# First FFN matmul and GELU of a fused attention + ternary-FFN layer: from two 2048-column halves to four 1024-column quarters per token tile

## The chip, the cores and the metric

One Trainium2 chip, all 8 of its cores. Each core runs the same program on its own half of the queries of one batch element (even or odd tokens). The metric is the time of one execution on the device in microseconds (us), that of the slowest core.

## What is computed

The input is 4 x 4096 tokens of width 1024. One post-norm layer: causal attention with 16 heads of 64, residual, layer norm, then an FFN made of two "bit-linear" layers, residual, layer norm. The FFN is what the change touches:

```python
def act_quant_fake(x):
    scale = 127.0 / jnp.clip(jnp.max(jnp.abs(x), axis=-1, keepdims=True), EPS, None)
    return jnp.clip(jnp.round(x * scale), -128.0, 127.0) / scale
def weight_quant_fake(w):
    scale = 1.0 / jnp.clip(jnp.mean(jnp.abs(w)), EPS, None)
    return jnp.clip(jnp.round(w * scale), -1.0, 1.0) / scale
def bitlinear(x, w, b):      # forward value
    return jnp.einsum('btd,hd->bth', act_quant_fake(x), weight_quant_fake(w)) + b
h = layernorm(x, ln1_w, ln1_b)
h = bitlinear(h, w1, b1)            # 1024 -> 4096
h = jax.nn.gelu(h, approximate=False)
h = layernorm(h, ln2_w, ln2_b)      # mean and variance over 4096
out = bitlinear(h, w2, b2)          # 4096 -> 1024
```

Note that the second layer norm and the second activation scale each need the whole row of 4096 before anything of it can be quantised: the sums of GELU and of its square are gathered while the GELU runs.

## The kernel before

The program is a list of steps. Each step names its engine, what it reads and writes, and an assumed duration. `Sched.reorder` (line 49) takes all steps as a graph and lays them out by list scheduling: at each point the engine that can start first takes, of its steps whose inputs are ready by the assumed durations, the one with the longest path to the end. `emit` then writes each engine's steps in that order, with semaphore waits for what a step depends on. So an engine executes strictly in the written order, and a step that waits blocks all steps behind it on that engine. A wait is always for a whole step, not for one instruction inside it.

Work is staged: K and V projection, attention in blocks of 512 queries, reading and ternarising w1 and w2, and then the FFN over NTIL = 16 tiles of 128 tokens. In the FFN w1 is resident in the big buffer `kvx`. Of w2, 8 of 32 chunks (128 x 1024) are resident and 24 are streamed anew for each tile from the DRAM tensor `w2spill` through six slots, by DMAs issued from POOL (line 411), each load of a slot once the matmuls on its old content are done.

Even tiles use one set of buffers (`par` = 0) and odd tiles another (`par` = 1). Hidden values of an even tile lie in `h2b`, those of an odd tile in a part of `kvx`, and by that the two can be told apart in the rows. PSUM has eight banks: `ps0` to `ps3` (each 128 x 512 f32) for the first matmul, `ps4` and `ps5` for the second, `pt0` and `pt1` for transposes. In the order of the program a tile goes through

- front (lines 1070 to 1199): x1 squared (L1082), its layer norm (L1104, L1109, L1119 on ACT; L1124 to L1134 on DVE), quantising (L1156, L1162 on ACT; L1167, L1174, L1181 on DVE), transposes (L1190, PE) and their copy to `q1t` (L1197, DVE)
- mm1 (`emit_ffn_mm1`, L1207 eight matmuls, L1212 one for the bias): for one half (2048 of the 4096 hidden columns) four steps, each 8 + 1 matmuls into one of the banks `ps0` to `ps3`. The second half writes the same four banks.
- gelu (`emit_ffn_gelu`): for one half one ACT step of four GELU instructions of 512 columns (L1230), with their sums, then DVE adds the four sums (L1245), and one ACT step squares 2048 columns (L1252) for the sum of squares
- tail (`emit_ffn_tail`): statistics (L1283 to L1302 on DVE, Ln and Exp L1307, L1312 on ACT, L1317 on DVE), normalising in four quarters (L1326 on ACT, L1334, L1340 on DVE), the maximum (L1346 four times, L1355), the scale (L1363 to L1381; L1372 is the value that ACT waits for), quantising in four quarters (L1389, L1396 on ACT; L1402, L1409 on DVE), transposes (L1425, PE), their copy to `q2t` (L1433, DVE), matmuls with w2 (L1450), bias (L1462, L1464), and then residual and last layer norm (L1471 to L1526)

Tile ti + 1's front and first mm1 half are emitted ahead of tile ti's tail, but it is the scheduler that decides the order on each engine. ACT needs a table load of its own whenever it goes from GELU to Ln/Exp or back (ACT_TABLE_LOAD in the rows); squares and scalings need none.

## Time and profile before

| what | us |
|---|---|
| median of 2 runs | 2856.97 (2856.73 to 2857.22) |
| the profiled execution | 2840.94 |
| its span, slowest core (core 5) | 2839.2 |
| spans of the 8 cores | 2812.5 to 2839.2 |
| PE busy (matmul) | 1827.8 |
| ACT busy | 1396.7 |
| DVE busy | 964.4 |
| POOL busy | 255.2 |

The rows further down come from the profiled execution. Its own time is 1.7 us above the span of its slowest core (2840.94 against 2839.2) and 16 us under the median of the runs. Busy times are sums over the whole program. No engine is busy all the time: which of them counts is seen only stage by stage, from who waits for whom.

### The profile page before, as it was taken

To read this page: it belongs to the slowest core of one execution; us is meant where nothing else is said; L and a number is where in the kernel's file an instruction comes from. 1 tells how busy PE (TensorE), PEld (TensorE's weight loads), DVE (VectorE), ACT (ScalarE), POOL (GpSimd) and SP (SyncE) were. 2 spreads that over 40 slices of the span, in tenths; PEclk is the share of its full clock that TensorE was granted. 3 is DMA by queue.
4 is the path that set the end of the run, shared out by engine and by line. 5 is a ranking of instruction groups with operands and counts; after the bars stand their busy time and mean duration, and the time that the engine had idled before them with its cause. 6 is when DMAs were issued, how large, how long until landed. Compare 5 with 4: busy or idle time off the path is not lost.

```text
span 2839.2 us, 31614 instructions; the slowest of 8 cores (2812.5 to 2839.2 us)
## 1 busy us (share of the span) xinstructions
PE 1827.8 (64%) x9412; PEld 690.6 (24%) x9412; DVE 964.4 (34%) x2239; ACT 1396.7 (49%) x2583; POOL 255.2 (9%) x454
## 2 busy tenths in 40 slices
PE   2999958787667675876771222465757566565756
PEld 1444422222221121222221112122222122222222
DVE  0111100000311113113245564274545555564544
ACT  0222217888478883674431223355364545554453
POOL 0000010000000000000000012030303121121303
PEclk9877769999866797888665555687878787887879
DMA  8112050000183301000104243241505142332415
GB/s 134 28 18 30 1 89 1 1 1 1 27 250 125 119 1 29 16 1 15 31 15 156 99 182 128 59 153 41 185 17 176 66 135 89 104 112 81 162 35 167
DMA packets 63004, 218.69 MB, mean 77 GB/s; under 512 B 12660, under 2 KB 12660, under 8 KB 60533
## 3 DMA queue, kind: packets, MB, share of 16 engines
q0 software_dynamic: 43040, 132.68, 17.0%
q1 hardware_dynamic: 16918, 67.21, 6.9%
q10 hardware_dynamic: 2880, 16.78, 1.7%
q8 instruction: 81, 1.33, 0.2%
q14 instruction: 85, 0.70, 0.1%
HBM read 227.64 MB, written 14.68 MB: 85 GB/s over the span
## 4 chain that ended last, share of the span: by engine, by line
PE 36%; ACT 19%; DVE 17%; issue 16%; DMA 11%; POOL 1%; DVEq 1%; ACTq 0%; SPq 0%; POOLq 0%
PE ps L463 10%; ACT ptb L607 6%; PE ps L1207 5%; PE ps L626 4%; PE ps L585 4%; DMA kvx<-w2spill 3%; PE ps L638 3%; PE ps L676 3%; ACT ptb L604 3%; DVE cvx L1346 2%; DMA wstA<-w 2%; DVE ternb L932 2%; DVE bbuf L1402 2%; PE ps L562 2%; ACT h2b L1230 2%
## 5 line engine op out<-in xcount | busy, mean ns | idle before, releaser
L604 ACT ACTIVATE ptb<-ps 128x512 bf16<-128x512 f32 (+7 forms) x640 | 338.0, 528 | 137.0 <-PE ps L642 102.1
L607 ACT ACTIVATE ptb<-ps 128x512 bf16<-128x512 f32 (+7 forms) x640 | 336.5, 526 | 0.0
L1207 PE MATMUL ps<-kvx,q1t 128*128 128x512 bf16 x1024 | 272.7, 414 | 94.8 <-DVE cvals L1368 79.5
L585 PE MATMUL ps<-QT,kvx 64*128 64x512 bf16 (+7 forms) x640 | 246.5, 385 | 130.7 <-ACT ptb L607 120.3
L463 PE MATMUL ps<-xT,qkvw_sb 128*128 128x512 bf16 x1024 | 281.5, 438 | 6.4 <-DVE xT L453 5.9
L626 PE MATMUL ps<-ptb,onescb 128*64 128x512 bf16 (+7 forms) x640 | 259.8, 406 | 21.0 <-DVE ptb L618 10.0
L1450 PE MATMUL ps<-kvx,q2t 128*128 128x512 bf16 x768 | 225.9, 427 | 73.2 <-DMA kvx<-w2spill 40.1
L638 PE MATMUL ps<-ptb,kvx 128*64 128x512 bf16 (+7 forms) x640 | 253.4, 396 | 26.7 <-DVE attnT L662 26.7
L630 PE MATMUL ps<-ptb,onescb 128*64 128x512 bf16 (+7 forms) x640 | 266.1, 416 | 0.0
L642 PE MATMUL ps<-ptb,kvx 128*64 128x512 bf16 (+7 forms) x640 | 254.6, 398 | 0.0
L588 PE MATMUL ps<-QT,kvx 64*128 64x512 bf16 (+7 forms) x640 | 253.4, 396 | 0.0
L615 DVE TENSOR_TENSOR ptb<-ptb,dmaskb 128x64 bf16<-128x64 bf16 x256 | 49.1, 192 | 597.4 <-ACT ptb L607 595.4
L949 PE MATMUL pt<-identb,ternb 128*128 128x128 bf16 x512 | 64.1, 307 | 203.3 <-ACT kvx L992 129.5
L585 PEld LDWEIGHTS ps<-QT,kvx 64*128 64x128 bf16 x640 | 60.5, 95 | 410.7 <-issue 407.9
L1207 PEld LDWEIGHTS ps<-kvx,q1t 128*128 128x128 bf16 x1024 | 97.6, 104 | 238.9 <-issue 160.6
L411 POOL DMA_DIRECT2D kvx<-w2spill x256 | 138.3, 541 | 90.1 <-PE ps L1450 52.9
L463 PEld LDWEIGHTS ps<-xT,qkvw_sb 128*128 128x128 bf16 x1024 | 108.7, 109 | 147.7 <-issue 130.5
L411 POOL DMA_DIRECT2D wsbuf<-w2spill x128 | 69.4, 543 | 750.5 <-PE ps L1450 738.5
L1450 PE MATMUL ps<-wsbuf,q2t 128*128 128x512 bf16 x256 | 80.4, 421 | 81.0 <-DMA wsbuf<-w2spill 29.7
L992 ACT ACTIVATE kvx<-pt 128x128 bf16<-128x128 bf16 x160 | 44.2, 277 | 165.3 <-DVE kvx L988 165.1
L1450 PEld LDWEIGHTS ps<-kvx,q2t 128*128 128x128 bf16 x768 | 70.0, 105 | 219.1 <-issue 184.1
L504 DVE COPY kvx<-pt 128x512 bf16<-128x512 bf16 x64 | 27.2, 424 | 265.1 <-PE pt L495 265.1
(168 smaller groups left out, 2758.9 us busy)
## 6 DMA issues: line engine op xcount, KB each, us to landing
kvx<-w2spill POOLq DMA_DIRECT2D x256, 256.0 KB, 4.1
wsbuf<-w2spill POOLq DMA_DIRECT2D x128, 256.0 KB, 3.9
wstA<-w SPq DMA_DIRECT2D x32, 512.0 KB, 4.9
wstA<-w SPq DMA_DIRECT2D x8, 2048.0 KB, 8.6
...
```

The source lines that it names most:

```text
L411: return eng.dma_start(dst, src)
L463: r = eng.matmul(ps[bk][:, 0:512], qkvw_sb[:, ec * 3 * E + typ * E + p * 128: ec * 3 * E + typ * E + (p + 1) * 128], xT1[:, ec * 512:(ec + ...
L585: eng.matmul(ps[sA][:, noff:512], kt_ap(kb, p, 0, 64), QT[0:64, p * 512 + noff:(p + 1) * 512], start=True, stop=True, tile_position=(0, 0))
L588: return eng.matmul(ps[sB][:, noff:512], kt_ap(kb, p, 64, 128), QT[64:128, p * 512 + noff:(p + 1) * 512], start=True, stop=True, tile_posi ...
L604: eng.activation(ptb[:, ptA + noff: ptA + 512], ps[sA][:, noff:512], AF.Exp, bias=cSH, scale=c0125)
L607: return eng.activation(ptb[:, ptB + noff: ptB + 512], ps[sB][:, noff:512], AF.Exp, bias=cSH, scale=c0125)
L626: eng.matmul(ps[5][0:64, noff:512], onesc[:, :], ptb[:, ptA + noff: ptA + 512], start=(kb == 0), stop=(kb == nkb - 1), tile_position=(0, 0 ...
L630: return eng.matmul(ps[5][64:128, noff:512], onesc[:, :], ptb[:, ptB + noff: ptB + 512], start=(kb == 0), stop=(kb == nkb - 1), tile_posit ...
L638: eng.matmul(ps[4][0:64, noff:512], v_ap(kb, 2 * p), ptb[:, ptA + noff: ptA + 512], start=(kb == 0), stop=(kb == nkb - 1), tile_position=( ...
L642: return eng.matmul(ps[4][64:128, noff:512], v_ap(kb, 2 * p + 1), ptb[:, ptB + noff: ptB + 512], start=(kb == 0), stop=(kb == nkb - 1), ti ...
L1207: eng.matmul(ps[nn][:, 0:512], q1t[:, pq + k * 128: pq + (k + 1) * 128], w1t_ap(k, hf * 2048 + nn * 512, hf * 2048 + nn * 512 + 512), star ...
L1450: r = eng.matmul(ps[4 + nn][:, 0:512], q2t[:, gb * 1024 + k * 128: gb * 1024 + (k + 1) * 128], rhs_ap(nn * 512, (nn + 1) * 512), start=(cc ...
```

## The change

A tile's 4096 hidden columns are now handled in four quarters of 1024, in mm1 and in gelu. A quarter `qx` has two mm1 steps, into banks `ps0`, `ps1` if it is even and `ps2`, `ps3` if it is odd, one ACT step with two GELU instructions, and one ACT step that squares 1024 columns. Only the odd quarters have the DVE steps behind them: the sum of four GELU sums (as before) and a new addition of two sums of squares. The matmuls, their shapes and the number of GELU instructions stay as they were. All line numbers behind line 1200 shift by a few: L1207 becomes L1210, L1212 L1214, L1230 L1233, L1245 L1259, L1252 L1246, and from L1283 on 12 is added.

```diff
-    def emit_ffn_mm1(ti, hf):
+    def emit_ffn_mm1(ti, qx):
         C = _tile_ctx(ti)
         pq, QN = C["pq"], C["QN"]
-        for nn in range(4):
-            def fmm1(eng, hf=hf, nn=nn, pq=pq):
+        bp = (qx % 2) * 2
+        for nn in range(2):
+            pn = bp + nn
+            def fmm1(eng, qx=qx, nn=nn, pq=pq, pn=pn):
+                c0 = qx * 1024 + nn * 512
                 for k in range(EC):
-                    eng.matmul(ps[nn][:, 0:512],
+                    eng.matmul(ps[pn][:, 0:512],
                                q1t[:, pq + k * 128: pq + (k + 1) * 128],
-                               w1t_ap(k, hf * 2048 + nn * 512,
-                                      hf * 2048 + nn * 512 + 512),
+                               w1t_ap(k, c0, c0 + 512),
                                start=(k == 0), stop=False)
...
             sd.step("tensor", fmm1,
-                    reads=[QN, "w1t", "onesrb", "b1crow", f"ps{nn}"],
-                    writes=[f"ps{nn}"], name=f"f{ti}mm1_{hf}_{nn}", dur=2.3)
+                    reads=[QN, "w1t", "onesrb", "b1crow", f"ps{pn}"],
+                    writes=[f"ps{pn}"], name=f"f{ti}mm1_{qx}_{nn}", dur=2.3)
...
-            for nn in range(4):
+            for nn in range(2):
                 r = eng.activation(
-                    h2(hf * 2048 + nn * 512,  hf * 2048 + nn * 512 + 512),
-                    ps[nn][:, 0:512], AF.Gelu, bias=f32(0.0),
+                    h2(qx * 1024 + nn * 512,  qx * 1024 + nn * 512 + 512),
+                    ps[bp + nn][:, 0:512], AF.Gelu, bias=f32(0.0),
...
         sd.step("scalar", fgel,
-                reads=[f"ps{nn2}" for nn2 in range(4)] +
-                      ["cv12", HNq[2 * hf], HNq[2 * hf + 1]] +
-                      [f"gco{gco + nn}" for nn in range(4)],
...
-                name=f"f{ti}gel{hf}", dur=1.9, table="gelu")
...
+                reads=[f"ps{bp}", f"ps{bp + 1}", "cv12", HNq[qx]] +
+                      [f"gco{gco + nn}" for nn in range(2)],
+                writes=[HNq[qx]] + [f"gco{gco + nn}" for nn in range(2)],
+                name=f"f{ti}gel{qx}", dur=1.0, table="gelu")
...
+            return eng.activation(abuf[:, pp + (qx % 2) * 1024:
+                                       pp + (qx % 2) * 1024 + 1024],
+                                  h2(qx * 1024, (qx + 1) * 1024),
                                   AF.Square, bias=f32(0.0), scale=f32(1.0),
-                                  accum_out=cvals[:, dstq:dstq + 1])
...
+        if qx % 2 == 1:
...
+            def f2q(eng, dstq=dstq, dstq2=dstq2):
+                return eng.tensor_add(cvals[:, dstq:dstq + 1],
+                                      cvx[:, dstq2 - 1:dstq2],
+                                      cvx[:, dstq2:dstq2 + 1])
...
     emit_ffn_front(0)
-    emit_ffn_mm1(0, 0)
-    emit_ffn_gelu(0, 0)
-    emit_ffn_mm1(0, 1)
-    emit_ffn_gelu(0, 1)
+    for qx in range(4):
+        emit_ffn_mm1(0, qx)
+        emit_ffn_gelu(0, qx)
     for ti in range(NTIL):
         if ti + 1 < NTIL:
             emit_ffn_front(ti + 1)
...
         emit_ffn_tail(ti)
         if ti + 1 < NTIL:
             emit_ffn_gelu(ti + 1, 0)
-            emit_ffn_mm1(ti + 1, 1)
-            emit_ffn_gelu(ti + 1, 1)
+            for qx in range(1, 4):
+                emit_ffn_mm1(ti + 1, qx)
+                emit_ffn_gelu(ti + 1, qx)
```

The scheduler lays the steps out anew. From tile 2 on the order repeats with each pair of an even and an odd tile. Four places of a pair matter below, one of them in words.

ACT, from the even tile's first GELU on (the values in `h2b` are the even tile's; L1493 and L1516, L1521 are the last layer norm of the tile two steps back, L1082 to L1119 the front of the odd tile). Before:

```order
L1230 ACTIVATE h2b,cvx<-ps,cvals 128x512 x4
L1252 ACTIVATE abuf,cvals<-h2b 128x2048
L1493 ACTIVATE abuf,cvals<-rbuf 128x1024
L1082 ACTIVATE abuf,cvals<-kvx 128x1024
L1516 ACTIVATE cvals<-cvals 128x1
L1521 ACTIVATE cvals<-cvals 128x1
L1104 ACTIVATE cvals<-cvals 128x1
L1109 ACTIVATE cvals<-cvals 128x1
L1119 ACTIVATE abuf<-kvx,cvals 128x1024
L1156 ACTIVATE ubuf<-abuf,cvals 128x1024
L1230 ACTIVATE h2b,cvx<-ps,cvals 128x512 x4
L1252 ACTIVATE abuf,cvals<-h2b 128x2048
```

The change, from the second quarter's GELU on:

```order
L1233 ACTIVATE h2b,cvx<-ps,cvals 128x512 x2
L1246 ACTIVATE abuf,cvx<-h2b 128x1024
L1505 ACTIVATE abuf,cvals<-rbuf 128x1024
L1082 ACTIVATE abuf,cvals<-kvx 128x1024
L1528 ACTIVATE cvals<-cvals 128x1
L1533 ACTIVATE cvals<-cvals 128x1
L1104 ACTIVATE cvals<-cvals 128x1
L1109 ACTIVATE cvals<-cvals 128x1
L1233 ACTIVATE h2b,cvx<-ps,cvals 128x512 x2
L1246 ACTIVATE abuf,cvx<-h2b 128x1024
L1119 ACTIVATE abuf<-kvx,cvals 128x1024
L1233 ACTIVATE h2b,cvx<-ps,cvals 128x512 x2
```

Quarters 2 and 3 stand on either side of the odd tile's L1119, where the second half stood behind L1156. Behind the last row shown come its square (L1246), then L1156 and L1162.

ACT again, where the even tile's quantising ends and the odd tile's GELU begins (values in `kvx`). Before:

```order
L1389 ACTIVATE ubuf<-h2b,cvals 128x1024 x2
L1396 ACTIVATE abuf<-ubuf 128x1024 x2
L1230 ACTIVATE kvx,cvx<-ps,cvals 128x512 x4
L1252 ACTIVATE abuf,cvals<-kvx 128x2048
L1230 ACTIVATE kvx,cvx<-ps,cvals 128x512 x4
L1252 ACTIVATE abuf,cvals<-kvx 128x2048
L1307 ACTIVATE cvals<-cvals 128x1
```

The change:

```order
L1401 ACTIVATE ubuf<-h2b,cvals 128x1024 x2
L1408 ACTIVATE abuf<-ubuf 128x1024
L1233 ACTIVATE kvx,cvx<-ps,cvals 128x512 x2
L1408 ACTIVATE abuf<-ubuf 128x1024
L1246 ACTIVATE abuf,cvx<-kvx 128x1024
L1233 ACTIVATE kvx,cvx<-ps,cvals 128x512 x2
L1246 ACTIVATE abuf,cvx<-kvx 128x1024
L1233 ACTIVATE kvx,cvx<-ps,cvals 128x512 x2
L1246 ACTIVATE abuf,cvx<-kvx 128x1024
L1233 ACTIVATE kvx,cvx<-ps,cvals 128x512 x2
L1246 ACTIVATE abuf,cvx<-kvx 128x1024
L1319 ACTIVATE cvals<-cvals 128x1
```

The odd tile's first GELU quarter now stands ahead of the even tile's last L1408 (L1396 before).

PE, behind the odd tile's first four mm1 groups, from the transposes of the even tile's first quantised quarter on (L1425, now L1437). Before:

```order
L1425 MATMUL pt<-identb,h2b 128x128 x8
L1450 MATMUL ps<-wsbuf,q2t 128x512 x2
L1207 MATMUL ps<-kvx,q1t 128x512 x8
L1212 MATMUL ps<-b1c,onesrb 128x512
L1207 MATMUL ps<-kvx,q1t 128x512 x8
```

The change:

```order
L1437 MATMUL pt<-identb,h2b 128x128 x8
L1210 MATMUL ps<-kvx,q1t 128x512 x8
L1214 MATMUL ps<-b1c,onesrb 128x512
L1462 MATMUL ps<-wsbuf,q2t 128x512 x4
L1210 MATMUL ps<-kvx,q1t 128x512 x8
L1214 MATMUL ps<-b1c,onesrb 128x512
L1210 MATMUL ps<-kvx,q1t 128x512 x8
```

One mm1 group of the odd tile comes ahead of the first matmuls with w2, three behind it; before, all four stood behind.

On DVE the copy of the odd tile's transposes to `q1t` (L1197), which its mm1 waits for, stood between the two first steps that lead from the even tile's maximum to its scale (behind L1363, ahead of L1368 and L1372, the value that ACT waits for); it now stands behind the scale. And DVE around the odd tile's statistics (L1433 copies of the even tile's transposes to `q2t`, for its matmuls with w2). Before:

```order
L1433 COPY q2t<-pt 128x1024
L1245 TENSOR_REDUCE cvals<-cvx 128x1 x2
L1433 COPY q2t<-pt 128x1024
L1283 TENSOR_TENSOR cvals<-cvals 128x1
L1284 TENSOR_TENSOR cvals<-cvals 128x1
L1290 TENSOR_SCALAR cvals<-cvals 128x1
L1292 TENSOR_SCALAR cvals<-cvals 128x1
L1297 TENSOR_TENSOR cvals<-cvals 128x1
L1302 TENSOR_TENSOR cvals<-cvals 128x1
```

The change:

```order
L1259 TENSOR_REDUCE cvals<-cvx 128x1
L1267 TENSOR_TENSOR cvals<-cvx 128x1
L1295 TENSOR_TENSOR cvals<-cvals 128x1
L1296 TENSOR_TENSOR cvals<-cvals 128x1
L1302 TENSOR_SCALAR cvals<-cvals 128x1
L1304 TENSOR_SCALAR cvals<-cvals 128x1
L1309 TENSOR_TENSOR cvals<-cvals 128x1
L1314 TENSOR_TENSOR cvals<-cvals 128x1
L1445 COPY q2t<-pt 128x1024
```

The even tile's second copy to `q2t` stood ahead of L1283, behind the sum of the GELU sums; now it stands behind the whole of the odd tile's statistics. POOL and SP have the same order as before.

## Rows read from the trace of the kernel before

**Rows 1.** Windows, the FFN stage: stretch, length, busy us per engine.
```profile
core 5: us, PE busy (x) PEld busy (x) DVE busy (x) ACT busy (x) POOL busy (x), PEclk, DMA share, GB/s
...
1807.00:2839.20 1032.20, 654.29 (x2837) 243.71 (x2835) 534.76 (x1009) 522.53 (x752) 204.41 (x378) 0.83 0.32 105
```

**Rows 2.** Chain that ended last: start and length, first mm1 of tiles 0, 2, 14.
```profile
1807.49 3.27 PE ps L1207 x8
...
1920.93 1.73 PE ps L1207 x8
...
2699.39 1.73 PE ps L1207 x8
```

**Rows 3.** Windows, four of six stretches of the pair of tiles 6 and 7.
```profile
2180.06:2217.68 37.62, 22.53 (x90) 8.11 (x88) 10.39 (x34) 21.34 (x38) 0.54 (x1) 0.82 0.09 33
...
2231.14:2261.93 30.79, 25.68 (x104) 9.36 (x102) 11.79 (x14) 19.35 (x29) 3.77 (x7) 0.85 0.10 28
2261.93:2278.19 16.26, 9.92 (x49) 3.14 (x48) 12.09 (x25) 6.33 (x7) 9.13 (x17) 1.00 0.90 315
...
2287.90:2311.41 23.51, 16.67 (x81) 6.73 (x82) 15.66 (x29) 6.55 (x11) 12.57 (x23) 0.85 0.79 246
```

**Rows 4.** Timeline of ACT in this pair: start, length, instruction, [idle before <-releaser].
```profile
2189.93 1.28 ACT L1230 ACT_TABLE_LOAD   x1 [18.70 <-PE ps L1212]
2191.22 0.69 ACT L1230 ACTIVATE h2b<-ps,cvals 128x512 bf16<-128x512 f32 x1
...
2194.15 1.91 ACT L1252 ACTIVATE abuf<-h2b 128x2048 bf16<-128x2048 bf16 x1
...
2197.28 1.06 ACT L1082 ACTIVATE abuf<-kvx 128x1024 bf16<-128x1024 bf16 x1
...
2201.33 1.24 ACT L1119 ACTIVATE abuf<-kvx,cvals 128x1024 bf16<-128x1024 bf16 x1 [0.70 <-DVE cvals L1114]
2206.36 1.15 ACT L1156 ACTIVATE ubuf<-abuf,cvals 128x1024 int8<-128x1024 bf16 x1 [3.79 <-DVE cvals L1147]
...
2208.82 0.69 ACT L1230 ACTIVATE h2b<-ps,cvals 128x512 bf16<-128x512 f32 x1
...
2217.68 3.72 ACT L1326 ACTIVATE abuf<-h2b,cvals 128x1024 bf16<-128x1024 bf16 x3 [0.86 <-DVE cvals L1317]
...
2231.14 1.15 ACT L1389 ACTIVATE ubuf<-h2b,cvals 128x1024 int8<-128x1024 bf16 x1 [8.34 <-DVE cvals L1372]
...
2238.05 2.00 ACT L1396 ACTIVATE abuf<-ubuf 128x1024 bf16<-128x1024 int8 x2
...
2257.00 0.69 ACT L1230 ACTIVATE kvx<-ps,cvals 128x512 bf16<-128x512 f32 x1 [9.82 <-PE ps L1212]
...
2259.87 1.91 ACT L1252 ACTIVATE abuf<-kvx 128x2048 bf16<-128x2048 bf16 x1
```

**Rows 5.** Timeline of PE in this pair.
```profile
2183.33 1.90 PE L1207 MATMUL ps<-kvx,q1t 128*128 128x512 bf16 x8
...
2230.86 3.30 PE L1207 MATMUL ps<-kvx,q1t 128*128 128x512 bf16 x8 [11.60 <-DVE cvals L1368]
...
2245.11 1.01 PE L1450 MATMUL ps<-wsbuf,q2t 128*128 128x512 bf16 x2 [3.63 <-DVE q2t L1433]
2245.91 3.62 PE L1207 MATMUL ps<-kvx,q1t 128*128 128x512 bf16 x8
...
2278.26 5.21 PE L1450 MATMUL ps<-kvx,q2t 128*128 128x512 bf16 x16 [3.02 <-DVE cvals L1372]
```

**Rows 6.** Timeline of DVE in this pair.
```profile
2230.03 0.69 DVE L1197 COPY q1t<-pt 128x1024 bf16<-128x1024 bf16 x1
...
2244.28 0.68 DVE L1433 COPY q2t<-pt 128x1024 bf16<-128x1024 bf16 x1
...
2259.99 0.69 DVE L1433 COPY q2t<-pt 128x1024 bf16<-128x1024 bf16 x1
```

**Rows 7.** Timeline of ACT in tile 0: its second half's first GELU.
```profile
1833.31 0.69 ACT L1230 ACTIVATE h2b<-ps,cvals 128x512 bf16<-128x512 f32 x1 [9.47 <-PE ps L1212]
```

53 lines of the change are left out of this document (28 added, 25 removed).

## The prediction

> **What bounds the kernel now.** The change touches the FFN alone, so I read the FFN stage first. It takes 1032.2 of the 2839.2 us, and no engine fills it: PE is busy 654, DVE 535, ACT 523 us [rows 1]. A stage like that is bound by a chain that runs from engine to engine. The second view is the chain of waits that ended last. It shows the period: the first matmul group of an even tile stands in it at 1920.93 for tile 2 and at 2699.39 for tile 14 [rows 2], six pairs of tiles apart, so 129.7 us a pair. Third come the timelines of ACT, PE and DVE for one pair, tiles 6 and 7, which I follow from 2180.06 to 2311.41.
>
> The reader should see four pieces there. (a) Even tile, mm1 to the start of its normalising at 2217.68: 37.6 us [rows 3, 4]. PE does four groups, and ACT waits 18.70 us for the last of them before it loads the GELU table [rows 4]. It then runs four GELUs, the square of 2048 columns, other tiles' small steps, and the odd tile's L1119 and L1156. For L1156 it stands idle 3.79 us, and only then comes the even tile's second GELU half at 2208.82, although its matmuls had long been done [rows 4]. (b) Normalising, maximum and scale, a DVE chain, up to ACT's L1389 at 2231.14 after 8.34 us of idling [rows 4]. (c) From there to the end of the odd tile's last square, 30.79 us [rows 3]. The odd tile's mm1 starts at 2230.86, but its second half only at 2245.91, behind two w2 matmuls that waited 3.63 us for a copy to `q2t` [rows 5]. ACT is idle 9.82 us until 2257.00 [rows 4]. (d) The odd tile's DVE chain, its quantising, and the streaming of w2 for the odd tile, 23.51 us with the DMA engines busy 0.79 of the time [rows 3], up to the next pair.
>
> **The change, part by part.** The matmuls are the same in number and shape, and so are the GELUs. Added are, per tile, two square instructions net (four of 1024 columns for two of 2048) and two additions on DVE. A square of 2048 columns takes 1.91 us, and 2.06 until what follows (2259.87 to 2261.93) [rows 3, 4]. An activation of 1024 columns with a sum (L1082) takes 1.06 us [rows 4], with the reading of its sum about 1.2. Two of them are 2.4, so ACT gets 0.35 us more per half, 11 us over 16 tiles. Almost all of this lies where ACT would idle, and behind the last GELU the square is shorter, 1.2 instead of 2.06. The number of table loads (1.28 us each [rows 4]) stays at six a pair: GELU, Ln/Exp, GELU, Ln/Exp, GELU, Ln/Exp, by the order.
>
> *Piece (a).* Three matmul groups lie between 2183.33 and the table load at 2189.93 [rows 4, 5], so 2.2 us each at full clock. The first quarter is ready at 2185.5, the second at 2189.9. Four GELUs take 2.93 us (2191.22 to 2194.15) [rows 4], two take 1.5. Table load, two GELUs and a square end at 2189.5, the second quarter's at 2192.6, 3.5 us ahead of before. What follows (L1493 to L1109) needs tile 5's residual, which comes at about the old time, so I give it 0 to 0.5 us. It used to end at about 2200.6, shortly ahead of L1119 at 2201.33 [rows 4]. Then: table load to 2201.9, third quarter's GELUs to 2203.4, square to 2204.6, L1119 (1.24) to 2205.9, fourth quarter to 2208.6. L1156 can start 3.79 us behind L1119, at 2209.7. So the fourth quarter now fills the hole. L1156 and L1162 end at 2212.0. Ln table load, Ln, Exp and the bias step on DVE are 2.3 us, or 3.0 as before, and the normalising starts at 2214.3 to 2215.0. Gain 2.7 to 3.4, up to 3.9 with the 0.5; I take 3.5. The copy L1197 (0.69 us [rows 6]) moves behind the scale; back-to-back it cost 0.6, which the scale gains. Piece (a) and (b): **4.1 us** (3.3 to 4.5).
>
> *Piece (c)*, counted from L1389's start, T. mm1 of the odd tile starts at T + 0.75 (it was T - 0.28, because the copy is late now). First group 3.6 (3.30 and its bias [rows 5]), then 2.2 each: first quarter at T + 6.5, second at T + 10.9. On ACT the third L1396 ends at about T + 8.0 (the pair of them starts at T + 6.9 [rows 4]); then table load and two GELUs to T + 10.8; only then the last L1396, to T + 11.8, 2.9 later than before. Queued behind it are DVE's last L1402, L1409 (2.5 us) and the copy to `q2t`, which starts at T + 14.4; it was 2244.28 - 2231.14 = T + 13.1 [rows 4, 6]. PE meanwhile does the third quarter's first group (to T + 13.6), waits for the copy, starts the w2 matmuls at T + 15.2, needs 0.9 for four of them and 6.5 for three groups: T + 22.6. It was 2257.00 - 2231.14 = T + 25.9 [rows 4]. Two GELUs and a short square end at T + 25.3, against 30.8. Gain 5.5 us if PE's clock is up. If the wait of 1.6 us puts it down again, the price is that of the row: the group behind the 3.63 us wait took 3.62 instead of 1.90, and all four groups 2257.00 - 2245.91 = 11.1 instead of 8.7 [rows 4, 5]. That is 1.7 to 2.4, a gain of 3.1. I take **5.0**, nearer to the warm end, since the wait is less than half of the one in the row.
>
> *Piece (d)* keeps its length: the same DVE steps stand between the odd tile's scale and the w2 stream. What is late next is the even tile's w2 stream. Its copy L1433 stood at 2259.99 [rows 6], 1.9 us ahead of the end of the odd tile's last square; it now stands behind the statistics, about 1.2 us after it, so 3.1 later in that frame. Behind it PE's matmuls of 16 chunks wait. Against that stand 3.02 us which PE waited for DVE at the end of this stream [rows 5], and 0.90 of the DMA engines' time at 315 GB/s [rows 3], so the stream can hardly be pressed. I take 0, bounds 0 and 1 us.
>
> *Tiles 0 and 1.* The second half's GELU waited 9.47 us for PE [rows 7], which had first waited for the first half's. Now PE runs eight groups on end: 1807.3 + 3.7 + 7 x 2.2 = 1826.4, and 2.7 for GELU and square: 1829.1. Before 1833.31 + 2.9 + 2.1 = 1838.3. Gain 9 us (8 to 11, as tile 1 gains on its own).
>
> *Sum.* 7 x (4.1 + 5.0) + 9 = **73 us**; ends 7 x (6.4 - 1) + 8 = 46 and 7 x 10 + 11 = 81. From the profiled execution's 2840.9 that is 2768. The median of the runs is 16 us higher, 2857.0, so I forecast 2784 there.
>
> A page of the Trainium skill speaks against it: "TensorE: Matmul & The Clock Gate", section on HAM oscillation, reports of a kernel waiting on its operands that "Adding PSUM double-buffering gave no further gain" (126.6 to 125.5 us). By that the sum would be near 0. Here the rows differ in what is waited for: ACT's 18.70, 3.79 and 9.82 us are waits for PE and DVE, with the DMA share at 0.09 and 0.10 in these stretches [rows 3, 4].
>
> **The rivals.**
> *Clock and copy eat the odd part.* mm1 of the odd tile is now cut at another place, and the granted clock was 0.85 over piece (c) [rows 3]. If all of it stays slow (2.4) and the stream costs its 1 us: 7 x (3.3 + 3.1 - 1) + 8 = 46, 2811. For it: each wait of 3 us and more in rows 5 is followed by a slow group. Against: PE's waits get shorter. Chance 0.17.
> *Nothing moves, because the stream of w2 sets the pace.* 0.90 and 0.79 DMA share in two stretches [rows 3], 39.8 of 131.4 us. If loads can't start earlier, what (a) and (c) gain is lost in waiting for them: 2857. Against: outside of these stretches DMA is idle, and six slots are loaded ahead. That page of the Trainium skill would say the same. Chance 0.05.
> *Slower.* L1433 behind the statistics: if no chunk of the even tile's stream is used before it, all 24 come after it at tile 7's pace, 23.5 us and 1.2, instead of 16.3 [rows 3]. That is 8.4 a pair later; with piece (a) alone gained, 4.3 slower a pair, some 30 in all less tile 0's 9: 2878. It decides only if the stream is late by more than the 9.1 us that the rest gains. Against: its first eight chunks stay ahead of the copy. Chance 0.04.
>
> **How the numbers follow.** Forecast 0.74, the rivals 0.17, 0.05, 0.04. Over 2% (57 us) is about what a measurement of this kernel can tell from no change. The forecast's own range is 2770 to 2800, and all of it is beyond 57 us. The three rivals (2811, 2857, 2878) lie within 2%; I leave 0.02 of their 0.26 to the last of them being worse than worked out. So: faster 0.74, same 0.24, slower 0.02. The range for 8 in 10 reaches to the first rival: 2768 to 2816.
>
> **What would show it.** Right: the even tile's L1338 3 to 4 us earlier behind its first mm1 group (34 instead of 37.6); ACT without idling ahead of the third quarter; L1401 to the odd tile's last square 25 to 27 us; even mm1 starts about 120.6 us apart. Wrong: a wait of PE at the end of the even w2 stream on DMA instead of on DVE; slow groups behind the w2 matmuls in (c); the last L1408 released by PE, which would mean that the odd GELU blocks ACT.

## The result, and the profile after

| | us |
|---|---|
| kernel before, ten runs beside the change | 2831.31 median (2797.21 to 2857.22) |
| kernel after, eleven runs | 2762.37 median (2747.81 to 2799.06) |
| ratio after/before | 0.9765, 95% interval 0.9718 to 0.9812 |
| profiled execution after, and its span (core 3) | 2744.98, 2743.4 |

Here and below medians and ranges are of all runs and ratios of the fast ones alone, since in some runs of either kernel half of the chip shows a lower granted clock and the time is longer by a few per cent.

The change makes the kernel faster by 2.35%, some 67 us. By the interval it is 1.9 to 2.8%: clear of noise, but that it is more than 2%, as I had forecast, is not quite shown. 73 us of 2831 would be a ratio of 0.974, inside the interval. The forecast of 2784 was 22 us too high, and 2762 lies below its range. The gain was forecast right; what it was taken from was not.

The stage first, as in [rows 1]. Window of the FFN stage on the slowest core of the kernel after: busy time of each engine, with the number of instructions, then granted clock, DMA share, GB/s.

```profile
1784.59:2743.40 958.81, 636.22 (x2832) 243.87 (x2830) 540.04 (x1041) 534.25 (x816) 203.76 (x378) 0.84 0.35 113
```

It was 1032.2 and is 958.8 us. PE is busy 636 instead of 654 us (fewer slow groups), DVE 540 instead of 535, ACT 534 instead of 523: 11 us more, as worked out for the squares. None fills the stage, as before.

The chain of waits of the kernel after, core 3, mm1's first groups of tiles 0, 2, 6, 8 and 14 (start, us, what), answers to [rows 2].

```profile
1784.59 2.76 PE ps L1210 x8
...
1885.77 1.73 PE ps L1210 x8
...
2125.86 1.73 PE ps L1210 x8
...
2246.71 1.73 PE ps L1210 x8
...
2610.89 1.73 PE ps L1210 x8
```

From tile 2 to tile 14 it is (2610.89 - 1885.77)/6 = 120.9 us a pair; it was 129.7. The forecast was 120.6. Tiles 0 and 1 take 101.2 us; they took 113.4.

Now pair 6/7. Stretches of the kernel after, core 3: the even tile's mm1 to its normalising, the even tile's L1401 to the odd tile's Ln table load, and two stretches of w2's stream; they answer to [rows 3].

```profile
2125.86:2158.07 32.21, 21.19 (x90) 7.80 (x88) 9.61 (x35) 22.14 (x42) 1.02 (x2) 0.90 0.14 51
2170.99:2197.80 26.81, 23.66 (x104) 9.06 (x104) 12.76 (x23) 19.92 (x33) 4.25 (x8) 0.91 0.14 41
2197.80:2213.00 15.20, 11.15 (x46) 4.34 (x46) 11.75 (x19) 6.43 (x7) 7.50 (x15) 0.78 0.84 260
2223.00:2246.71 23.71, 17.17 (x81) 6.80 (x82) 15.70 (x29) 6.55 (x11) 12.53 (x23) 0.85 0.80 255
```

The same pair on ACT, kernel after (start, us, engine, line, operation, in square brackets the idle time ahead and who ended it); it answers to [rows 4]. L1233 is now the GELU, L1246 the square, L1338 the normalising, L1401 and L1408 the quantising.

```profile
2130.14 1.28 ACT L1233 ACT_TABLE_LOAD   x1 [12.07 <-PE ps L1214]
...
2133.02 1.06 ACT L1246 ACTIVATE abuf<-h2b 128x1024 bf16<-128x1024 bf16 x1
...
2140.09 1.06 ACT L1505 ACTIVATE abuf<-rbuf 128x1024 bf16<-128x1024 f32 x1 [2.95 <-DVE rbuf L1487]
...
2145.98 0.69 ACT L1233 ACTIVATE h2b<-ps,cvals 128x512 bf16<-128x512 f32 x1
...
2149.71 0.67 ACT L1233 ACTIVATE h2b<-ps,cvals 128x512 bf16<-128x512 f32 x1
...
2153.60 1.15 ACT L1156 ACTIVATE ubuf<-abuf,cvals 128x1024 int8<-128x1024 bf16 x1 [1.23 <-DVE cvals L1147]
...
2158.07 3.61 ACT L1338 ACTIVATE abuf<-h2b,cvals 128x1024 bf16<-128x1024 bf16 x3 [0.36 <-DVE cvals L1329]
...
2170.99 1.15 ACT L1401 ACTIVATE ubuf<-h2b,cvals 128x1024 int8<-128x1024 bf16 x1 [7.91 <-DVE cvals L1384]
...
2181.60 1.05 ACT L1408 ACTIVATE abuf<-ubuf 128x1024 bf16<-128x1024 int8 x1
...
2189.30 0.69 ACT L1233 ACTIVATE kvx<-ps,cvals 128x512 bf16<-128x512 f32 x1 [3.03 <-PE ps L1214]
...
2193.60 0.69 ACT L1233 ACTIVATE kvx<-ps,cvals 128x512 bf16<-128x512 f32 x1 [1.61 <-PE ps L1214]
...
2197.81 1.28 ACT L1319 ACT_TABLE_LOAD   x1 [1.52 <-DVE cvals L1314]
```

ACT loads the GELU table 12 us after its last work instead of 18.70: two groups are enough now. The fourth quarter (2149.71) runs inside the wait for L1156, which was 3.79 us of idling and is 1.23. On the odd tile 9.82 us of idling have become 3.03 and 1.61.

PE and, in the second fence, DVE of the same pair answer to [rows 5, 6].

```profile
2125.70 1.89 PE L1210 MATMUL ps<-kvx,q1t 128*128 128x512 bf16 x8
...
2171.68 3.57 PE L1210 MATMUL ps<-kvx,q1t 128*128 128x512 bf16 x8 [10.78 <-DVE cvals L1389]
...
2186.13 1.02 PE L1462 MATMUL ps<-wsbuf,q2t 128*128 128x512 bf16 x4 [1.30 <-DVE cvals L1259]
2186.99 1.89 PE L1210 MATMUL ps<-kvx,q1t 128*128 128x512 bf16 x8
...
2198.51 1.02 PE L1462 MATMUL ps<-kvx,q2t 128*128 128x512 bf16 x4 [1.87 <-DVE q2t L1445]
...
2213.34 4.05 PE L1462 MATMUL ps<-kvx,q2t 128*128 128x512 bf16 x18 [0.71 <-DMA kvx<-w2spill]
```

```profile
2170.84 0.69 DVE L1197 COPY q1t<-pt 128x1024 bf16<-128x1024 bf16 x1
...
2195.15 0.16 DVE L1259 TENSOR_REDUCE cvals<-cvx 128x1 f32<-128x4 f32 x1 [8.62 <-ACT kvx L1233]
...
2197.67 0.69 DVE L1445 COPY q2t<-pt 128x1024 bf16<-128x1024 bf16 x1
```

PE's wait ahead of the even tile's first w2 matmuls, which stand between the odd tile's mm1 groups, is 1.30 us; before it was 3.63 and the group behind it ran at half pace (3.62). Now the group behind takes 1.89. Last, the copy L1445 of the even tile is where it was expected, behind the odd tile's statistics, and PE waits for it (1.87).

### The profile page after: what moved, and what is told of

Same layout as the page of the kernel before. It is cut to its first block, busy times and chain, and to the rows that moved or that the text cites. A ratio compares the mean times of both kernels' runs of the same rounds, so it can differ in the third digit from the quotient of the medians.

```text
span 2743.4 us, 31814 instructions; the slowest of 8 cores (2699.6 to 2743.4 us)
## 1 busy us (share of the span) xinstructions
PE 1793.9 (65%) x9412; PEld 686.8 (25%) x9412; DVE 969.9 (35%) x2271; ACT 1410.6 (51%) x2647; POOL 253.6 (9%) x454
## 4 chain that ended last, share of the span: by engine, by line
PE 40%; ACT 16%; issue 15%; DVE 15%; DMA 12%; POOL 1%; DVEq 1%; ACTq 0%; SPq 0%; POOLq 0%
PE ps L463 9%; ACT ptb L607 6%; PE ps L1210 5%; PE ps L626 4%; PE ps L585 4%; PE ps L1462 3%; DMA kvx<-w2spill 3%; PE ps L638 3%; PE ps L676 3%; ACT ptb L604 3%; PE ps L562 2%; DMA w2spill<-wstage 2%; DVE cvx L1358 2%; DVE ternb L932 2%; DMA onesfb<-onesf 2%
## 5 line engine op out<-in xcount | busy, mean ns | idle before, releaser
L1210 PE MATMUL ps<-kvx,q1t 128*128 128x512 bf16 x1024 | 259.0, 398 | 78.6 <-DVE cvals L1389 75.5
L463 PE MATMUL ps<-xT,qkvw_sb 128*128 128x512 bf16 x1024 | 267.4, 421 | 6.0 <-DVE xT L453 5.9
L1210 PEld LDWEIGHTS ps<-kvx,q1t 128*128 128x128 bf16 x1024 | 94.5, 101 | 209.3 <-issue 122.7
L626 PEld LDWEIGHTS ps<-ptb,onescb 128*64 128x64 bf16 x640 | 71.5, 112 | 178.7 <-issue 176.4
```

The costliest lines, as they stand in the source:

```text
L463: r = eng.matmul(ps[bk][:, 0:512], qkvw_sb[:, ec * 3 * E + typ * E + p * 128: ec * 3 * E + typ * E + (p + 1) * 128], xT1[:, ec * 512:(ec + ...
L626: eng.matmul(ps[5][0:64, noff:512], onesc[:, :], ptb[:, ptA + noff: ptA + 512], start=(kb == 0), stop=(kb == nkb - 1), tile_position=(0, 0 ...
L1210: eng.matmul(ps[pn][:, 0:512], q1t[:, pq + k * 128: pq + (k + 1) * 128], w1t_ap(k, c0, c0 + 512), start=(k == 0), stop=False)
```

## The experiments

To compare executions I use two lengths besides the time: the start of the FFN stage (first mm1 group of tile 0) and the stage itself, from there to the end of the span, each as the mean of the eight cores of the profiled execution. I also cut the pair at four instructions, as in the prediction: A is the even mm1 to the even normalising, B from there to the even L1401, C to the odd Ln table load, D to the odd L1401, E to the next even mm1. The values are read from the timelines and are means over pairs 1 to 6 (tiles 2 to 13) and all cores.

| kernel | start | stage | A | B | C | D | E |
|---|---|---|---|---|---|---|---|
| before | 1785 | 1034.1 | 36.7 | 13.2 | 31.5 | 15.2 | 33.4 |
| before_again | 1757 | 1036.7 | 36.8 | 13.2 | 31.5 | 15.1 | 33.8 |
| after | 1764 | 960.6 | 32.5 | 12.9 | 26.8 | 15.4 | 33.4 |
| change_again | 1759 | 963.4 | 32.5 | 12.9 | 26.8 | 15.4 | 33.6 |
| change_third | 1753 | 961.2 | 32.5 | 12.9 | 26.8 | 15.4 | 33.4 |
| even_only | 1774 | 1001.1 | 32.6 | 12.9 | 32.3 | 15.3 | 33.5 |
| odd_only | 1752 | 999.3 | 36.8 | 12.7 | 26.8 | 15.4 | 33.8 |
| long_square | 1751 | 960.6 | 31.4 | 12.9 | 27.5 | 15.7 | 33.2 |
| long_square_again | 1760 | 960.8 | 31.4 | 12.9 | 27.5 | 15.6 | 33.4 |
| copy_early | 1755 | 969.5 | 32.6 | 12.9 | 27.3 | 15.4 | 34.0 |
| gelu_per_bank | 1769 | 986.9 | 31.8 | 15.9 | 28.0 | 15.4 | 33.7 |
| no_stream_before | 1753 | 958.7 | 36.6 | 12.5 | 24.3 | 15.1 | 31.7 |
| no_stream_change | 1759 | 896.7 | 28.6 | 13.4 | 23.6 | 15.6 | 31.6 |
| thin_before | 1757 | 1011.7 | 36.9 | 13.2 | 31.7 | 15.1 | 30.8 |
| thin_change | 1754 | 941.6 | 32.5 | 12.9 | 26.8 | 15.4 | 31.6 |
| lat0_before | 1765 | 1005.4 | 36.6 | 12.5 | 24.6 | 15.4 | 36.4 |
| lat0_change | 1775 | 945.4 | 28.5 | 13.4 | 23.6 | 16.1 | 37.2 |

The stage repeats within 3 us in two executions of before and in three of the change, and differs by 1035.4 - 961.7 = 73.7 us. Single cores spread more (951 to 970 in the three of the change), and E differs by 0.4 between the two executions of before. The start does not repeat: 1753 to 1785, though nothing ahead of the FFN differs in any of these kernels.

**Which part of the change does it.** Quarters on the even tiles alone or on the odd tiles alone; every other step keeps the place that it has in the full change, and mm2 (the matmuls with w2) and the copy to `q2t` beside the halves that of before. The even tile's halves in odd_only stand where they stood on ACT before, the second one behind L1156. The edit of even_only, abridged; odd_only has 1 in place of 0 (`all_quarters` is on only while the order of the full change is worked out).

```diff
+    def qtr(ti):
+        return all_quarters[0] or ti % 2 == 0
...
+    def first_mm1(ti):
+        (emit_ffn_mm1 if qtr(ti) else emit_ffn_mm1h)(ti, 0)
```

> Quarters on even tiles alone, odd tiles in halves as before, every step else in the order of the full change. The measure is the FFN stage of the slowest core, from its first mm1 group to the end of its span: 1031.9 us before, 959.0 with the full change. Chain theory (each cut shortens its own piece of the chain): pieces (a) and (b) give 4.1 a pair, tile 0 gives 9: a stage of about 994, so 38 of the 73 us. Rival, the gain is one thing that needs both (PE must run ahead on both tiles): under 15 us, a stage above 1017. Rival, w2 stream sets the pace: near 1032.

> Quarters on odd tiles alone, even tiles in halves with their old place on ACT, the rest in the order of the full change. Chain theory: piece (c) gives 5.0 a pair, the copy that went behind the scale 0.6, tile 1 some 1 to 3: a stage of about 991, 40 us gained, and the two halves of the change add up to the whole within 8 us. Rival, both needed: above 1017. Clock rival: the even tile starts later, so waits are as before, and mm1 groups of the odd tile behind the w2 matmuls stay slow (3.6 us for one), a gain of 3 a pair, stage about 1005.

even_only measured 2810.9 us, ratio 0.985 (0.975 to 0.996); odd_only 2779.1, ratio 0.987 (0.977 to 0.996). By the stage the even tiles alone gain 34.3 us and the odd tiles alone 36.1, together 70.4 of 73.7. (Cores 0 to 3 of even_only, whose clock over 100 to 250 us was 0.95 to 0.99 where the other four had 0.78 to 0.84, give 36.8 for the even tiles.) So the two gains add up, and neither needs the other. The table says where each lies: A is 32.6 in even_only and 36.8 in odd_only, C the other way round, 32.3 and 26.8. I had expected gains of 38 and 40 us, so both are some 4 us short. In even_only C is 0.8 us longer than in before, and the timelines say why: counted from ACT's first quantising step of the even tile (L1389 before), the odd mm1 starts at +0.77 us in even_only, odd_only and the change, and at -0.28 in before, because its copy L1197 now stands behind the scale; with halves, its last group then ends 0.8 us later. Against that B gains 0.3. In odd_only no piece is longer than in before by more than 0.4.

One thing these runs leave open. On the even tile the edit changes two things, the size of the step and its place on ACT (ahead of L1156 instead of behind it). Halves in the new place were not run, so how much of A's 4.2 us is owed to the place alone isn't shown.

**Does the square's cut matter?**

Squares of 2048 columns behind each second quarter, as before, in place of those of 1024 (abridged).

```diff
-        def f2qq(eng, qx=qx, dstq2=dstq2):
-            return eng.activation(abuf[:, pp + (qx % 2) * 1024:
-                                       pp + (qx % 2) * 1024 + 1024],
-                                  h2(qx * 1024, (qx + 1) * 1024),
...
+            def f2q(eng, hf=hf, dstq=dstq):
+                return eng.activation(abuf[:, pp: pp + 2048],
+                                      h2(hf * 2048, (hf + 1) * 2048),
```

> The full change, but with the squares as before: one of 2048 columns behind each second quarter. Chain theory: only the last square of the odd tile is on the chain, 2.0 instead of 1.2 us, so 7 to 8 times 0.8: 6 us slower than the full change, a stage of about 965. Rival, ACT's instruction count costs: 0.35 us less on ACT per half would then make it up to 11 us faster, stage 948.

> The change with one square of 2048 columns per half in place of two of 1024. Its first look had the median 2725 against the change's 2774 in that call, but the same FFN stage, 961 against 963 us. Theory: the edit is worth nothing in the FFN stage (961 plus or minus 3), and the medians differed only by the clock in the stages ahead of it; so beside the change on one chip the ratio of the two is within 1% of 1. Rival: fewer ACT instructions are worth 1 us a pair and more, stage 950, ratio 0.985 or less against the change.

The first time 2725.4 us, ratio 0.969 (0.962 to 0.977), beside 2773.9 and 0.972 of change_again; the second time 2758.2, ratio 0.974 (0.964 to 0.984), beside 2732.2 and 0.965 of change_third. The order of the two turned round, and the stage is the change's both times (960.6 and 960.8), 4 us shorter than I had expected. A is 1.1 us shorter, since ACT has one square less to do ahead of the fourth quarter; C is 0.7 longer, since the last square is long again. It is worth nothing that can be measured. The medians alone, 2725 against 2774 us, would have been taken for a find.

**Where the copy stands.**

```diff
     sd.reorder(0)
+    for ev in range(2, NTIL, 2):      # f{ev}e2_2 ahead of f{ev + 1}2ca
+        ...
+            sd.steps.insert(dst, sd.steps.pop(src))
```

> The full change, with the even tile's second copy to q2t moved back ahead of the odd tile's statistics on DVE, in pairs 1 to 7. I priced this move at 0, bounds 0 and 1 us a pair. Chain theory: stage within 3 us of the full change (956 to 962). Rival, the late copy delays the w2 stream: 7 us faster, stage 952. Rival: the copy now delays the statistics, slower by up to 0.6 a pair.

In two runs copy_early took 2781.2 and 2732.3 us, which says nothing beside the change's 2724 to 2812. Its stage, in one profiled execution, is 8 us longer than the change's (969.5 against 961.7), one us a pair; the rival that I had named would cost up to 0.6. ACT of copy_early, core 2, in pair 6/7:

```profile
2177.06 1.28 ACT L1319 ACT_TABLE_LOAD   x1 [1.96 <-DVE cvals L1314]
```

The wait for the statistics is 1.96 us; in the change it is 1.52. The copy of 0.69 us stands in the way of the DVE chain to which ACT is listening. That is the 0.4 by which C is longer, 3 of the 8 us. What the early copy should buy, earlier matmuls, brings nothing: E is 34.0 against 33.4 to 33.6, though E alone can differ by 0.4 from one execution to the next, so the rest of the 8 us is less certain. So the late copy, which I had named as the change's danger, costs nothing and spares the odd tile's statistics a wait.

**The stream of w2.** First all loads but the first six are left out (no_stream_before, no_stream_change). When that turned out to move the order that the scheduler in the kernel, the planner, writes, they were put back with one sixteenth of their columns (thin_before, thin_change). The matmuls then read what lies in the slots, so these four kernels compute wrong values; only their time is of use.

```diff
-            if si >= len(w2_streamed):
+            if si >= NSTSL or ti > 0:
```

```diff
-            ssl2 = si % NSTSL
-            dma("gpsimd", wst_ap(ssl2),
-                w2sp_d[cc2 * 128:(cc2 + 1) * 128, :], f"dt{ssl2}",
+            ssl2, cw2 = si % NSTSL, (1024 if ti == 0 and si < NSTSL else 64)
+            dma("gpsimd", wst_ap(ssl2)[:, 0:cw2],
+                w2sp_d[cc2 * 128:(cc2 + 1) * 128, 0:cw2], f"dt{ssl2}",
```

> The kernel before, but only the first six of the w2 chunks are ever loaded; all other loads of w2 chunks in the FFN are left out, and the matmuls read what lies in the slots. If the w2 stream only bounds piece (d), about 23.5 us of it shrink to PE's pace, by 7 to 10 us a pair: a stage of 960 to 980 us. Rival, the stream sets the pace everywhere: below 940.

> The changed kernel with the same loads left out. Chain theory: the gain of the change is made where DMA is idle, so it is the same without the stream, 65 to 80 us between the two kernels without stream: a stage of 885 to 910. Rival, the stream takes part of the change's gain (it was cut to the 73 seen): the difference is clearly over 85 us. Rival, the gain comes from loads that start earlier: the difference is under 50 us.

One run each: 2719.9 and 2682.5 us, stages 958.7 and 896.7, which are 62.0 apart where I had expected 65 to 80. Read naively, the stream costs before 77 us and the change 65, and the change hides 12 us of it. The columns A and C forbid that: A fell from 32.5 to 28.6 in the change and C from 31.5 to 24.3 in before, and in C hardly anything is loaded ([rows 3] has a DMA share of 0.10 there). With fewer steps the planner had written another order. For before it differs, on ACT, in the even tile's quantising, from the second L1396 on:

```
-L1396 ACTIVATE abuf<-ubuf 128x1024
-L1389 ACTIVATE ubuf<-h2b,cvals 128x1024 x2
-L1396 ACTIVATE abuf<-ubuf 128x1024 x2
 L1230 ACTIVATE kvx,cvx<-ps,cvals 128x512 x4
+L1396 ACTIVATE abuf<-ubuf 128x1024
+L1389 ACTIVATE ubuf<-h2b,cvals 128x1024
 L1252 ACTIVATE abuf,cvals<-kvx 128x2048
+L1396 ACTIVATE abuf<-ubuf 128x1024
+L1389 ACTIVATE ubuf<-h2b,cvals 128x1024
+L1396 ACTIVATE abuf<-ubuf 128x1024
```

The first GELUs of the odd tile go ahead of the even tile's remaining quantising, and PE is let on with its second half earlier. So these two runs measured stream and order together. The thin loads keep the order of ACT, PE, DVE and SP word for word.

> The kernel before with the streamed w2 chunks cut: from tile 0's seventh load on, each load brings 64 of the 1024 columns (the matmuls then use what is left in the slot; the rest of each load is left out). Steps and order stay the same on every engine, which they did not where the loads were left out. If the stream costs what those runs said, the FFN stage is 955 to 965 us, 75 less than before's 1034 to 1037; if their other order had its part in it, 965 to 1000.

> The same cut of the loads in the changed kernel. Theory: the 73 us come from ACT and PE handing over in halves, and the stream costs both kernels the same, so the stage is shorter than thin_before's by 70 to 76. Rival: the change also hides some of the stream, as the runs without loads seemed to say; then the difference is 62 or less. Third case: the stream eats some of the gain, and without it the difference is 80 or more.

Stages 1011.7 and 941.6 (2789.3 and 2704.7 us, one run each, before 2799.9 beside them). The stage of thin_before is longer than in either case that I had expected. Fifteen sixteenths of the stream's bytes cost before 24 us and the change 20, most of it in piece E (33.4 to 30.8 and 31.6), and the change is worth 70.1 us without them. The groups of w2 matmuls by line, each kernel's slowest core, show why it is so little. Before, thin_before, the change, thin_change, each from slots of `wsbuf` (busy, mean ns of one, idle ahead and what ended it):

```profile
L1450 PE MATMUL ps<-wsbuf,q2t 128*128 128x512 bf16 x256 | 80.4, 421 | 81.0 <-DMA wsbuf<-w2spill 29.7 <-DVE rbuf L1475 26.0 <-DVE q2t L1433 25.1
```

```profile
L1450 PE MATMUL ps<-wsbuf,q2t 128*128 128x512 bf16 x256 | 76.9, 417 | 44.6 <-DVE q2t L1433 22.1 <-DVE rbuf L1475 21.8 <-DMA wsbuf<-w2spill 0.6
```

```profile
L1462 PE MATMUL ps<-wsbuf,q2t 128*128 128x512 bf16 x256 | 80.2, 427 | 58.6 <-DVE rbuf L1487 25.4 <-DMA wsbuf<-w2spill 23.3 <-DVE cvals L1259 9.5
```

```profile
L1462 PE MATMUL ps<-wsbuf,q2t 128*128 128x512 bf16 x239 | 69.1, 406 | 34.9 <-DVE rbuf L1487 23.6 <-DVE cvals L1259 9.4 <-issue 1.1
```

And the matmuls from `kvx` slots, before and thin_before:

```profile
L1450 PE MATMUL ps<-kvx,q2t 128*128 128x512 bf16 x768 | 225.9, 427 | 73.2 <-DMA kvx<-w2spill 40.1 <-DVE cvals L1372 13.3 <-DVE q2t L1433 11.0
```

```profile
L1450 PE MATMUL ps<-kvx,q2t 128*128 128x512 bf16 x768 | 215.6, 426 | 87.7 <-DVE cvals L1372 42.7 <-DVE q2t L1433 41.4 <-DMA kvx<-w2spill 2.8
```

PE's waits for DMA, 40.1 + 29.7 = 70 us in before, fall to 3.4, and in their place come waits for DVE (L1372 from 13.3 to 42.7, L1433 from 11.0 to 41.4). All idling ahead of the two groups falls only from 154.2 to 132.3 us. Two thirds of the DMA waits only stood ahead of a wait for DVE that was there anyway.

**The planner's order by itself.** All loads in place, and the planner told that a streamed load takes no time. That gives ACT, PE and DVE word for word the order of the runs without loads.

```diff
-                name=f"f{ti}wl{si}")
+                name=f"f{ti}wl{si}", lat=0.0)
```

> The kernel before with the planner's latency of a streamed w2 load at 0 instead of 2.5 us; that alone gives ACT, PE and DVE word for word the order of no_stream_before, with all loads in place. Theory: the order is worth 1036 - 959 - 24 = 53 us, so the FFN stage is 975 to 1000 us. Rival: the order is only good because nothing is loaded, and with the stream PE waits for chunks: stage 1020 or more.

> The changed kernel with the same edit of the planner's latency. Theory: 961 - 897 - 20 = 44 us are the order's, so the stage is 915 to 935 us, and the change is still worth 50 to 70 over lat0_before; the time is then some 40 us under the change's. Rival: the tile's streamed chunks are now waited for ahead of the next tile's mm1, and the stage is 955 or more.

lat0_before: 2788.6 us, ratio 0.986 (0.975 to 0.997), stage 1005.4, 30 us under before. lat0_change: 2736.2, ratio 0.965 (0.954 to 0.975), stage 945.4, 16 us under the change: the shortest stage of a kernel that does all the work. I had expected 975 to 1000 and 915 to 935, by taking the stream's cost for the same in either order. It is not: in this order all loads together cost 1005.4 - 958.7 = 47 us and 945.4 - 896.7 = 49. A and C fell as far as in the runs without loads (C to 24.6 in lat0_before, A and C to 28.5 and 23.6 in lat0_change), but E grew by 3.0 to 3.8 us, where PE meets the chunks; one row of lat0_change, core 0, end of the odd tile's stream:

```profile
2220.81 0.59 PE L1462 MATMUL ps<-wsbuf,q2t 128*128 128x512 bf16 x2 [1.93 <-DMA wsbuf<-w2spill]
```

In the one order the change is worth 73.7 us, in the other 60.0. The new order takes a part of the same waits out: C in lat0_before is 24.6 with halves, less than the change's 26.8. So for piece C quarters are one of two ways to the gain; A stays at 36.6 with halves in both orders. By whole times lat0_change and change_third cannot be told apart (0.965 and 0.965 against before); its advantage is shown by the stage alone.

**One step finer.**

One step for each bank (abridged).

```diff
-        def fgel(eng, qx=qx, gco=gco, bp=bp):
-            r = None
-            for nn in range(2):
-                r = eng.activation(
+        for nn in range(2):
+            def fgel(eng, qx=qx, gco=gco, bp=bp, nn=nn):
+                return eng.activation(
...
+            sd.step("scalar", fgel,
+                    reads=[f"ps{bp + nn}", "cv12", HNq[qx], f"gco{gco + nn}"],
+                    writes=[HNq[qx], f"gco{gco + nn}"],
+                    name=f"f{ti}gel{qx}_{nn}", dur=0.5, table="gelu")
```

> One step finer: each GELU of 512 columns is a step of its own that needs only its own PSUM bank, with one square of 2048 columns per half. Theory (hand-over is the cost): where GELU waits for PE, the first of two can start 2.2 us earlier, but the second is what the chain waits for, and it ends 0.75 us earlier at most, twice a pair, so 7 x 1.5 = 10 us at best: stage 951 to 963. Rival: two halves that alternate have already taken what the hand-over cost, and the planner's other order (the single GELUs placed by its own costs) gives back as much as it gains or more: stage 963 to 985.

In one point the kernel that ran is not the one described there: its squares are the change's, 1024 columns each.

2768.4 us, ratio 0.977 (0.969 to 0.986), stage 986.9: 25 us longer than the change, a little over the rival's upper end. A is 31.8, the gain that the finer hand-over makes. But B is 15.9 instead of 12.9, and C 28.0 instead of 26.8. ACT of gelu_per_bank, core 2 (L1335 is the normalising):

```profile
2168.01 2.37 ACT L1335 ACTIVATE abuf<-h2b,cvals 128x1024 bf16<-128x1024 bf16 x2 [0.37 <-DVE cvals L1326]
2170.32 1.15 ACT L1156 ACTIVATE ubuf<-abuf,cvals 128x1024 int8<-128x1024 bf16 x1
2171.94 1.24 ACT L1335 ACTIVATE abuf<-h2b,cvals 128x1024 bf16<-128x1024 bf16 x1 [0.47 <-DVE bbuf L1343]
```

And DVE of the same core, between the maxima and the scale:

```profile
2180.88 1.28 DVE L1167 SCALAR_TENSOR_TENSOR bbuf<-abuf,cvals,bbuf 128x1024 bf16<-128x1024 bf16 x1
...
2182.66 1.21 DVE L1174 SCALAR_TENSOR_TENSOR abuf<-bbuf 128x1024 bf16<-128x1024 bf16 x1
```

In the new order the next tile's quantising, L1156, stands in the middle of the four normalisings, and its DVE steps L1167 and L1174 between the maximum and the value that ACT waits for: 3.0 us on the chain to win 0.7. So this run shows what the finer step cost with the order that came with it, not what the step alone would do.

**The base.**

> The kernel before, unaltered, once more for a second profile. If the miss is in the base, its FFN stage is 1026 to 1043 us on all cores as in the first profile and its start differs between cores and executions, all with the granted clock of the first 600 us. Rival: the FFN stage itself moves by more than 10 us on the same core.

> The changed kernel itself, unaltered, once more. If the miss is in the base (time ahead of the FFN stage differs from execution to execution, not by the change), its FFN stage is again 955 to 964 us on all cores, while the start of that stage differs between cores and from the last execution by more than 10 us. Rival, the change's own gain varies: the FFN stage itself moves by more than 10 us.

> The changed kernel as it is, a third time, to stand beside the other two of this call. The FFN stage again 960 to 964 us (mean of the cores), start of the stage 1752 to 1766. If the time of an execution is set by the granted clock in the K/V projection and not by the kernel's edit, the executions of this kernel fall on one line with those of before: the slower ones have the lower clock on their slowest core (some 60 us between 0.76 and 0.80). If the spread had another cause, time and clock would be unrelated.

before_again took 2804.4 us, beside a before of 2803.6; change_again 2773.9 (2728.1 to 2811.7), ratio 0.972 (0.962 to 0.982); change_third 2732.2 (2723.7 to 2748.1), ratio 0.965 (0.958 to 0.973). Beside these and the other variants the kernel before ran 24 times, from 2794.1 to 2861.8 us. Each execution has a mean granted clock on its slowest core: it was 0.804 in the fastest of the 24 and 0.764 in the slowest. A straight line through them falls by 16.4 us for 0.01 of clock (correlation -0.92). One through the eight executions of change_again and change_third falls by 17.0 (-0.98), and at a clock of 0.80 the two lines are 72.1 us apart (2808.0 and 2735.9). With the twelve executions of the first result added it falls by 15.6 (-0.97) and stands at 2740.9, 67 us below. So whole times at equal clock give 67 to 72 us, and the stage is the better measure.

In the executions that were profiled the clock is lost ahead of the FFN. Stretches of the K/V projection: first the profiled execution of before (core 5), then change_third (core 0), whose code is the same there.

```profile
110.00:120.00 10.00, 10.00 (x46) 4.46 (x45) 0.85 (x2) 2.89 (x5) 0.00 (x0) 0.81 0.01 2
...
100.00:150.00 50.00, 47.60 (x231) 21.91 (x230) 7.27 (x18) 13.59 (x20) 0.74 (x1) 0.80 0.15 24
150.00:200.00 50.00, 47.64 (x225) 21.79 (x224) 7.32 (x18) 12.98 (x20) 0.74 (x1) 0.77 0.15 22
```

```profile
110.00:120.00 10.00, 9.95 (x56) 4.89 (x56) 1.27 (x3) 3.86 (x6) 0.00 (x0) 1.00 0.01 2
...
100.00:150.00 50.00, 47.29 (x273) 23.75 (x278) 8.12 (x20) 16.49 (x24) 0.74 (x1) 1.00 0.20 36
150.00:200.00 50.00, 45.46 (x270) 22.94 (x273) 10.67 (x27) 15.11 (x22) 0.74 (x1) 0.96 0.14 22
```

PE is busy 0.95 and 0.91 to 0.95 of the time. At 0.80 it does 231 matmuls in 50 us, at 1.00 it does 273. In before's profile all eight cores had 0.78 to 0.84 over 100 to 250 us, in change_third all had 0.95 to 0.98; that execution of before reached the FFN 32 us later in the mean. The edit has no part in it: before_again, the same kernel as before, had 0.97 to 0.99 there and reached the FFN 28 us earlier than before. The slowest profiled execution took 2841 us; of the longer ones, up to 2862, no trace says where their time went.

## Why the prediction was right or wrong

**The step that failed** is the last of the sum: "The median of the runs is 16 us higher, 2857.0, so I forecast 2784 there." The median stood on two runs that lay within 0.5 us of each other, and I took that agreement for the base. Both were at the slow end: the ten runs of the comparison, these two among them, have a median of 2831.3, the other eight all lie below them (2797 to 2849), and 24 later ones gave 2794 to 2862. Taken from 2831.3, the same 73 us forecast 2758, 4 us from what was measured. The range was at fault as well: its low end, 2768, is only 16 us below the forecast, the profiled execution less 73, and left no room for a base below the profile's 2841. The profile that I had showed a granted clock of 0.785 on the slowest core, and I never asked how far the time ahead of the FFN can move. The 16 us by which the profile and the median differed were the only hint of it, and they pointed the wrong way. What made those two runs slow stays open, as no clock of theirs is on record; in the executions that have one, time goes with it.

**The sum**, 73 us with ends 46 and 81, was right: 73.4 us on the slowest cores (1032.2 to 958.8), 73.7 over five profiles, 67 to 72 by whole times at equal clock. Its terms:

- *Piece (a), 3.5 us*, measured 4.2 (A from 36.7 to 32.5). The mechanism is as told: the fourth quarter fills the wait for L1156. It was under-sized. What follows the second quarter was to end at 2200.6 in before's frame, 20.5 us behind the mm1 of 2180.06, and that mm1 had begun with a slow group, which took 3.22 us where it took 1.89 in the core's other pairs and in the change; it ends 18.8 us behind it (2144.67 - 2125.86), 0.4 sooner than forecast once the slow group's 1.3 are allowed for. From L1156 to the normalising I had 4.6 to 5.3 us and it is 4.5 (2153.60 to 2158.07). These two make up the missing 0.7.
- *The copy L1197 behind the scale, 0.6 us*, measured 0.3 (B from 13.2 to 12.9). That the odd mm1 starts a microsecond later for it was in the sum for piece (c) (T + 0.75; it is T + 0.77).
- *Piece (c), 5.0 us*, measured 4.7 (C from 31.5 to 26.8). T + 25.3 was worked out for a warm PE; the stretch is 26.8 to the table load, which stands 1.5 us behind the last square (2196.29 to 2197.81), so 25.3 is met to 0.1. PE's wait was 1.30 and not 1.6 us, and the group behind it was not slow.
- *Piece (d), 0*, is 0 within the noise: D and E together are 48.6 and 48.9 in the two executions of before and 48.8 to 49.0 in the change. The copy's later place was priced as a danger; in copy_early the stage without it is one us a pair longer, 0.4 of it surely, in C.
- *Tiles 0 and 1, 9 us*, measured 12.2 by the slowest cores' chains and 11 in the mean of the cores: 8.8 in A (34.1 to 25.3), which is the term that I worked out, 3.6 in C of this first pair (16.8 to 13.2), which I had said "gains on its own" and had left to the upper end, and 1.6 lost in B and D.
- *Squares, 0.35 us a half*: ACT got 11 us busier (534.25 against 523), and this shows nowhere else.

That the total came out to 0.4 us is in part luck: piece (a) and tiles 0 and 1 were put 0.7 us a pair and 2 to 3 us too low, and the copy and piece (c) 0.6 us a pair too high.

**The rivals.** "Clock and copy eat the odd part" is ruled out: the groups behind the w2 matmuls take 1.89 us. "The stream of w2 sets the pace" is ruled out by the thin loads: fifteen sixteenths of the bytes are worth 20 to 24 us, and the gain is 70.1 us without them and 73.7 with all loads. The Trainium skill's "TensorE: Matmul & The Clock Gate", section on HAM oscillation, tells of one kernel where adding PSUM double-buffering gave no further gain. In this kernel it came out otherwise: the banks alternate in two pairs, and some 73 us came of that and of the order that goes with it, since ACT and PE had been waiting for each other (18.70 and 9.82 us in [rows 4]). "Slower, because the copy stands behind the statistics" is not borne out: the kernel is faster, and with the copy ahead of them (copy_early) it is no faster still.

**What would show it** came out: normalising at 32.2 us behind mm1 (forecast 34), L1401 to the last square's end 25.3 (25 to 27), even mm1 starts 120.9 us apart (120.6). "ACT without idling ahead of the third quarter" did not quite: 2.95 us of waiting for tile 5's residual, L1487, are left there. In lat0_change, where the residual comes earlier, that wait is 0.36 us and A is 28.5 instead of 32.5; a good half of the next gain in A was in that row. Of the signs of being wrong one showed in part: at the end of the even tile's w2 stream PE waits 0.71 us for DMA in the pair above (2213.34), where it was 3.02 for DVE, while on other cores and in other pairs it mostly still waits for DVE, and D has not grown. The slow groups behind the w2 matmuls and a last L1408 released by PE did not show.
